# A pair's two context blocks into two groups of 32 bank rows, moved by eight smaller copies

## The diff under test

The contexts of the two blocks of a pair went to bank rows 0 to 31, at columns 0 to 127 and 128 to 255. They now go to rows 0 to 31 and 32 to 63, both at columns 0 to 127, and the matmuls of the two blocks alternate. ScalarE copied both blocks of a group of heads at once, 32x64 elements, four copies a pair; it now copies one block at a time, 32x32 elements, eight copies a pair.

```diff
--- before.py
+++ after.py
@@ -799,10 +799,12 @@
                 if i >= 1 and p == 0:
                     act.wait_ge(v_emptied, V_AT[("out", i - 1)] + 1)
                 key = ("ctx", i, p)
-                ctx = ring(key)[0:C, 0:256].rearrange("c (t q s) -> c q s t", q=HEADS // 2, s=2)
                 act.wait_ge(a_filled, A_AT[key] + 1)
-                for q in range(HEADS // 2):
-                    last = act.activation(CT[C * q:C * q + C, :, 32 * p:32 * p + 32], ctx[:, q, :, :], ACT.Copy)
+                for k in range(2):
+                    ctx = ring(key)[C * k:C * k + C, 0:128].rearrange("c (t q s) -> c q s t", q=HEADS // 2, s=2)
+                    at = 32 * p + BLK * k
+                    for q in range(HEADS // 2):
+                        last = act.activation(CT[C * q:C * q + C, :, at:at + BLK], ctx[:, q, :, :], ACT.Copy)
                 last.then_inc(a_emptied, 1)
 
             def high_parts(n, p):
@@ -1075,18 +1077,17 @@
                     if place(i)[1] == 0:
                         pe.wait_ge(head_loaded[place(i)[0]], 16)
                 for k in range(2):
-                    blk_no = 2 * p + k
-                    part = slice(128 * k, 128 * k + 128)
                     if p not in far_pairs(i):
-                        last = pe.matmul(o[0:C, part], chead[place(i)[0]][:, :], PT[u % 2][0:HEAD_KEYS, k, :],
+                        last = pe.matmul(o[C * k:C * k + C, 0:128], chead[place(i)[0]][:, :], PT[u % 2][0:HEAD_KEYS, k, :],
                                          start=True, stop=True)
                         continue
-                    pe.matmul(o[0:C, part], cwin[i % 2][:, blk_no, :], PT[u % 2][0:WIN, k, :],
+                    pe.matmul(o[C * k:C * k + C, 0:128], cwin[i % 2][:, 2 * p + k, :], PT[u % 2][0:WIN, k, :],
                               start=True, stop=False)
+                if p in far_pairs(i):
                     for g in range(4):
-                        last = pe.matmul(o[0:C, 128 * k + 32 * g:128 * k + 32 * g + 32],
-                                         G[i % 2][:, 4 * blk_no + g, 0:C], PT[u % 2][:, 2 + k, 32 * g:32 * g + 32],
-                                         start=False, stop=(g == 3))
+                        for k in range(2):
+                            last = pe.matmul(o[C * k:C * k + C, 32 * g:32 * g + 32], G[i % 2][:, 4 * (2 * p + k) + g, 0:C],
+                                             PT[u % 2][:, 2 + k, 32 * g:32 * g + 32], start=False, stop=(g == 3))
                 last.then_inc(a_filled, 1)
 
             def queries_turned(n):
```

## The computation

```python
c_kv = x @ W_dkv                                  # 32 wide
I = einsum(relu(q_i . k_i), idx_w)                # local keys +inf, later ones -inf
_, idx = top_k(I, 96)
value = (c_kv @ W_uv)[bi, idx]
scores = (q_c . key_c + q_r . key_r) * scale
attn = softmax(scores)
out = einsum('bhlk,bhlkd->bhld', attn, value)
return out @ W_out
```

## Baseline

| | before |
|---|---|
| median of 3 runs | 1261.33 us |
| profiled execution | 1261.6 us |
| its span | 1259.8 us |
| TensorE busy | 1114.9 us (88%) |
| VectorE busy | 1028.2 us (82%) |
| ScalarE busy | 683.0 us (54%) |
| GpSimd busy | 538.2 us (43%) |
| mean granted TensorE clock | 0.931 |
| output product's wait for `CT`, 420 to 940 us | 10.0 us in 16 waits |

### Its profile

One profiled execution on the slowest core, in us unless ns is written; L12 is line 12 of the kernel. 1 busy time (PEld: TensorE's weight loads), 2 busy tenths in 40 slices (PEclk: granted clock), 3 DMA queues, 4 the chain that ended last, 5 costly groups with the idle time before them and its releaser, 6 DMA issues. The chain is left out here.

```text
span 1259.8 us, 26587 instructions
## 1 busy us (share of the span) xinstructions
PE 1114.9 (88%) x8535; PEld 900.5 (71%) x8535; DVE 1028.2 (82%) x2056; ACT 683.0 (54%) x1701; POOL 538.2 (43%) x902
## 2 busy tenths in 40 slices
PE   3899999999765779899899998989867899999997
PEld 3688888888543558677677786877756688888885
DVE  5699999999567797787889988874237799999997
ACT  3455555555483555655556655564655455555554
POOL 2123333232002564655667767476633233343331
PEclk9899999999765689999899999998986899999999
DMA  2567666775122110111111111011001777666773
GB/s 53 108 141 158 150 146 142 155 154 117 44 75 79 38 38 12 42 42 42 36 42 42 42 43 36 15 42 42 8 12 28 152 155 154 147 145 147 156 151 77
DMA packets 90584, 107.38 MB, mean 85 GB/s; under 512 B 58048, under 2 KB 73600, under 8 KB 82304
## 3 DMA queue, kind: packets, MB, share of 16 engines
q1 hardware_dynamic: 90496, 106.23, 37.6%
HBM read 101.59 MB, written 4.60 MB: 84 GB/s over the span
## 5 line engine op out<-in xcount | busy, mean ns | idle before, releaser
L260 ACT ACTIVATE silu_f<-bank 128x512 f32<-128x512 f32 x264 | 157.9, 598 | 245.1 <-PE bank L401 243.8
L192 POOL CAST whi_f<-raw_f 128x256 fp32r<-128x256 f32 (+1 forms) x132 | 75.5, 572 | 358.5 <-issue 270.8
L399 PE MATMUL bank<-xhi_f,whi_f 128*128 128x512 f32 x528 | 211.4, 400 | 1.5 <-issue 1.5
L401 PE MATMUL bank<-xhi_f,wlo_f 128*128 128x512 f32 x528 | 211.2, 400 | 0.0
L400 PE MATMUL bank<-xlo_f,whi_f 128*128 128x512 f32 x528 | 210.1, 398 | 0.0
L348 DVE TENSOR_TENSOR act_f<-gated_f,mask_f 128x512 f32<-128x512 f32 x256 | 182.7, 714 | 30.2 <-DMA mask_f<-mask_dram_f 14.9
L353 DVE TENSOR_TENSOR alo_f<-act_f,ahi_f 128x512 fp32r<-128x512 f32 x264 | 199.2, 755 | 0.4
L338 DVE TENSOR_TENSOR gated_f<-silu_f,bank 128x512 f32<-128x512 f32 x256 | 174.4, 681 | 5.8 <-PE bank L401 2.6
L269 ACT ACTIVATE ahi_f<-act_f 128x512 fp32r<-128x512 f32 x264 | 165.1, 625 | 24.1 <-DVE act_f L348 20.5
L911 DVE TENSOR_SCALAR hot<-idxb,keyno 128x1024 f16<-128x1024 f16 x256 | 148.4, 623 | 0.0
L1043 PE MATMUL bank<-ctab,hot 128*128 128x128 f16 x2048 | 127.2, 221 | 9.4 <-DVE G L953 6.4
(11 more groups left out here) (195 smaller groups left out, 1989.5 us busy)
## 6 DMA issues: line engine op xcount, KB each, us to landing
mask_f<-mask_dram_f SPq DMA_DIRECT2D x128, 512.0 KB, 6.3
idxb<-idx_dram SPq DMA_DIRECT2D x60, 256.0 KB, 3.6
raw_f<-n_ffn_expert_gate_k_dram SPq DMA_DIRECT2D x64, 64.0 KB, 5.7
raw_f<-in_ffn_expert_up_k_dram SPq DMA_DIRECT2D x64, 64.0 KB, 5.5
raw_f<-n_ffn_expert_down_k_dram SPq DMA_DIRECT2D x64, 64.0 KB, 5.1
muq_dram<-qsp SPq DMA_DIRECT2D x4, 512.0 KB, 3.5
muq<-muq_dram SPq DMA_DIRECT2D x16, 128.0 KB, 2.2
cwin<-cpad SPq DMA_DIRECT2D x80, 16.0 KB, 1.8
```

Source lines behind the costliest of these rows:

```text
L260: act_e.activation(silu[m % 2][:, :], gate_ps[m % 2][:, :], ACT.Silu).then_inc(silu_done, 1)
L399: pe.matmul(out, whi[slot][:, i, :], hi, start=first, stop=False)
L401: return pe.matmul(out, wlo[slot][:, i, :], hi, start=False, stop=last)
```

## On the chip

The edit cost 1.0% of the run time.

| | before | after |
|---|---|---|
| median (7 runs each) | 1262.22 us | 1276.49 us |
| lowest to highest | 1258.39 to 1263.59 | 1269.62 to 1277.59 |
| ratio to before, 95% interval | | 1.0104 [1.0084, 1.0123] |
| span of the profiled execution | 1259.8 us | 1274.7 us |
| mean granted TensorE clock | 0.931 | 0.915 |

What follows compares the result with a forecast made beforehand. No engine was taken as full in the attention loop, TensorE nearest (55.42 us of 60). Longer copies on the path, +15 us, less 12 us of shorter attends, net about +3, gave 1264 us, between 1248 and 1280.

Steps and rivals of the forecast that it cites:

- the three outcomes: Whole kernel against before: faster by over 0.3% chance 0.31, within 0.3% 0.26, slower by over 0.3% 0.43.
- Matmuls of two blocks in different bank rows run side by side: TensorE's attend step: two row groups overlap, saving 0.37 us a far pair, 22 us of TensorE over 60 pairs.
- Eight copies take 0.65 us more than four: ScalarE's context step: eight 32x32 copies take 1.54 us against 0.89, +0.65 us a pair, +41 us over 64 pairs.
- Where they meet: Tile end and next queries: steps 0.28 us longer twice a tile, output product waits 0.4 more; about 15 us.
- How much of each shows in the time: On the path: about +15 us from copies at tile ends, less 12 us from two shorter attends a tile.
- The sum: Attention loop: about +0.95 us a tile, 15 us, less TensorE's 12 us in long-gather steps; net about +3 us.
- The way to the other side: Copies vanish in ScalarE's 126.0 us wait for minima, TensorE's gain holds for two thirds of pairs: 1247 us; no chance given.

## Looking back

### Why the prediction was right in direction and too small

The main cause: the eight small copies are longer than the four large ones, 1.56 against 0.89 us a pair, and with the grouped matmuls in place they cost over 20 us (27 us by 1276.5 us against 1249.9 us with four copies of the old size, which leave out the second block's contexts; 21 to 24 us if each is held against the kernel before that was timed beside it). The grouped matmuls give back only 10 us of that (1249.9 us against 1259.8 us before). Part of what the copies cost comes by way of TensorE's clock: in the last four tiles TensorE's waits for ScalarE's copies (of contexts, turned weights and the next queries) grow from 8.2 to 17.0 us, its granted clock falls from 0.93 to 0.79, and what it does there slows down. With plain matmuls put into these waits and ScalarE's work unchanged, the clock read 0.97 and the kernel took 1263.8 us, 12.0 us less than the change timed beside it (1275.8 us).

That shows the clock as a cause of its own. It does not show that 12 of the 14 us by which the change is slower are the clock's, since 0.97 is above the 0.93 of the kernel before, which was never filled. An estimate from the stretches of the last four tiles: between the levels 1.00 and 0.50, a mean of 0.79 over 120.5 us is 51 us at the lower level, 0.97 over 107.5 us is 6 us, and 0.93 over 105.8 us is 15 us. The filling took away 44 of these us and 12.95 us of time; at that price the 36 us that the change added are worth some 10 us.

The forecast was 1264 us between 1248 and 1280, with slower the likeliest of the three outcomes (0.43); the measured time is 1276.5 us. The change costs 14 us where the forecast had 3.

- Matmuls of two blocks in different bank rows run side by side, 0.37 us less for a pair's attend step (the matmuls that make its contexts): right, and a little under. The step fell by 0.46 us, from 1.06 to 0.60. The Trainium skill, "TensorE: Matmul & The Clock Gate", "Part 3: Packing small matmuls", says that matmuls on different column tiles run concurrently in the array; the trace agrees, with 960 records of gathered keys in 27.4 us instead of 51.2.
- Eight copies take 0.65 us more than four: right. It was 0.67 us at the tile's end that was read (1.56 - 0.89); one copy takes 185 ns instead of 210. The Trainium skill, "ScalarE: Activation LUTs", "What ACT_TABLE_LOAD costs", states 0.833 ns for each element of a row above a fixed part; by that figure halving 64 elements would take an estimated 27 ns off, and the trace shows 25.
- Where they meet: a tile's end becomes longer, since TensorE waits for the contexts' copies and then the turned weights. Right: that wait was 0.21 us before and 0.90 us after at the same place of a tile, the wait before the output product rose from 10.0 to 20.6 us over the loop, and the wait for the next queries from 5.4 to 15.0 us.
- How much of each shows in the time: both sizes were too large and nearly cancelled. The sum let all four attends of a tile count whole, 22 to 24 us in all, and the grouping alone gave 10; TensorE was then waiting longer for GpSimd's divided softmax weights, 23.3 us instead of 14.3. The sum's copies were worth (2 x 0.65 + 0.4) x 16 = 27 us with the clock unchanged. The traces show 10.7 us for the first twelve tiles and about 5 us for the last four (107.5 us with the waits filled against 102.5 us with four copies), so 16 us.
- The clock: missed. No term of the sum had it; the stretch that was read, 680 to 740 us, reads 1.00. Holding the clock up was worth 12.0 us, as much as lies between the forecast of 1264 and the measured 1276.5. That the run with the clock held up took 1263.8 us, as the sum said, is luck: two errors cancel in it, a gain and a cost that were each forecast more than 10 us too large. The Trainium skill, "TensorE: Matmul & The Clock Gate", "What's actually happening", says that a gate sets the array's clock by how busy it has lately been; by that rule filling the waits brings the rate back, and the traces agree, 0.79 to 0.97.
- The way to the other side, longer copies vanishing in ScalarE's wait for VectorE's minima: that wait fell by 18.1 us (126.0 to 107.9) while the copies grew by 40.9 us (53.8 to 94.7), so at most 18.1 of the 40.9 us went there. In the last four tiles VectorE is busy for 43 of 120 us and gives little to hide behind.

It stays open how much the kernel before would gain from such matmuls in its own waits, which no run tried, and why the change's own runs spread over 8 us (1269.6 to 1277.6) while the filled kernel's spread over 2; the listed clock goes with them, 0.920 in the shorter runs and 0.915 in the longer ones.

### What to carry to other kernels

Halving the size of ScalarE's small copies saved an eighth of each (185 against 210 ns) and doubled their number. Freeing TensorE by way of more and smaller copies did not pay here, where ScalarE is what TensorE waits for next; count the copies as a chain, not as busy time. Read the granted clock of every stage of the loop, the thin last tiles above all: here a wait of 1.61 us was followed by some 10 us at half clock. And compare where each tile ends in the two traces before looking for a cause, since equal ends can hide a gain and a loss of 10 us each, as they did here at the twelfth tile (832.31 and 832.97 us).

### What was not expected of the hardware

- A kernel became 12.0 us faster (1275.8 to 1263.8 us) by 116 matmul records whose results nobody reads, 104 of them within the stretch of the last four tiles.
- The clock fell behind a wait of 1.61 us. In the change TensorE stood 1.61 us at 900 to 902 us and then worked on; the clock was at the lower of its two levels (1.2 of 2.4 GHz, shown as 0.50) from about 903.5 to 913.5 us. At the end of the loop it stood there without a break:

```profile
940.00:955.00 15.00, 8.47 (x93) 5.87 (x92) 2.00 (x8) 9.01 (x40) 1.81 (x3) 0.50 0.00 0
```

- The copies into CT do not overlap: four of 211 ns take 0.89 us and eight of 186 ns take 1.56 us, so they start about 226 and 196 ns apart. The copies into PT do (80x256, then 128x256): in the kernel before, one of 0.38 us starts at 646.00 and the next at 646.28 us. Why the one kind overlaps and the other does not, no run shows.
